# Last edge layer: 24 of 1612 tiles of source rows fetched row by row by ScalarE instead of gathered by GpSimd

### What is the reference?

```python
def _gcn_forward(x, edge_index, edge_weight, W, b, gamma, beta):
    ...
    xw = x @ W
    msgs = xw[src] * norm[:, None]
    out = jax.ops.segment_sum(msgs, dst, num_segments=n) + b
    ...
    return jax.nn.relu(out)
```

### Which lines change?

Tiles 94, 158, ..., 1566 of the last edge layer are no longer gathered by GpSimd. ScalarE loads their source indices and brings in each row with a copy of its own, into slots 34 and 35 by turns; it waits for the tile before the last of its own to be used. SyncE waits for these rows too before it announces their group. The slot table is built with five more operations of VectorE; tile 30 goes to slot 34 in all layers and, as in the first three layers tiles 94, 158, ..., is still gathered by GpSimd, into slot 34 or 35.

```diff
-SLOTS = RING + 2
+SLOTS = RING + 4
+APART, APART_AT = 64, 30
+HAS_APART = -(-(TILES - APART_AT) // APART)
...
             then(v.tensor_tensor(slot_i, slot_i, last_i, ALU.add))
+            then(v.tensor_scalar(turn_i, tile_t, APART.bit_length() - 1, 1, op0=ALU.arith_shift_right,
+                                 op1=ALU.bitwise_and))
+            then(v.tensor_scalar(last_i, tile_t, APART - 1, None, op0=ALU.bitwise_and))
+            then(v.tensor_scalar(last_i, last_i, float(APART_AT), None, op0=ALU.is_equal))
+            then(v.scalar_tensor_tensor(out=last_i, in0=turn_i, scalar=float(RING + 2 - APART_AT % RING),
+                                        in1=last_i, op0=ALU.add, op1=ALU.mult))
+            then(v.tensor_tensor(slot_i, slot_i, last_i, ALU.add))
...
+def apart(t):
+    return t % APART == APART_AT
+
+def slot_of(t):
+    return RING + 2 + t // APART % 2 if apart(t) else t % RING
+
+def gathered_on_pool(layer, t):
+    return not by_row(t) and not (layer == 3 and apart(t) and t >= APART)
...
-        for u in range(GRP):
-            t = GRP * g + u
-            if not by_row(t):
+        for t in range(GRP * g, GRP * g + GRP):
+            if gathered_on_pool(layer, t):
                 pool.indirect_dma_start(
-                    out=rows[:, t % RING, :], out_offset=None, in_=table[:, :],
+                    out=rows[:, slot_of(t), :], out_offset=None, in_=table[:, :],
...
+class ScalarRows:
...
+    def fetch(self, act, w, slot_free):
+        for k in range(1, HAS_APART):
+            at = P * (APART * k + APART_AT)
+            act.dma_start(self.src[:, k, :], w["src"][at:at + P].rearrange("(a e) -> a e", a=1)
+                          ).then_inc(self.listed, 16)
+        regs = [act.alloc_register(f"{self.name}_apart{r}") for r in range(16)]
+        act.wait_ge(self.listed, 16 * (HAS_APART - 1))
+        for k in range(1, HAS_APART):
+            if k >= 2:
+                act.wait_ge(slot_free, (APART * (k - 2) + APART_AT) // GRP + 1)
+            for r in range(P):
+                if r % 16 == 0:
+                    act.load(regs, self.src[0:1, k, r:r + 16])
+                node = act.snap(regs[r % 16], min_val=0, max_val=N - 1)
+                act.dma_start(self.rows[r:r + 1, RING + 2 + k % 2, :],
+                              self.table[bass.ds(node, 1), :]).then_inc(self.landed[k % 2], 16)
+        for k in range(2):
+            act.wait_ge(self.landed[k], 16 * P * len(range(2 - k, HAS_APART, 2)))
+
+    def wait(self, sp, g):
+        k = g * GRP // APART
+        if 1 <= k < HAS_APART and g == (APART * k + APART_AT) // GRP:
+            sp.wait_ge(self.landed[k % 2], 16 * P * ((k + 1) // 2))
...
             helper.wait(sp, g - 1)
+            if scalar_rows is not None:
+                scalar_rows.wait(sp, g - 1)
             sp.sem_inc(rows_ready, 1)
...
+        @block.scalar
+        def _(act):
+            scalar_rows.fetch(act, w, slot_free)
```

More of the change, by code:

```diff
@@ L886, in by_row @@
     return t % PERIOD == PERIOD - 1
+def apart(t):
[4 more added lines that the diff above has]
+    return not by_row(t) and not (layer == 3 and apart(t) and t >= APART)
 def gathered_count(layer, g):
-    tiles = [t for k in range(g % RING_GROUPS, GATHERS, RING_GROUPS) for t in range(GRP * k, GRP * k + GRP)
-             if not by_row(t)]
-    return 16 * (layer * len(tiles) + sum(t < GRP * g + GRP for t in tiles))
+    of = [range(GRP * k, GRP * k + GRP) for k in range(g % RING_GROUPS, GATHERS, RING_GROUPS)]
+    return 16 * (sum(gathered_on_pool(l, t) for l in range(layer) for tiles in of for t in tiles)
+                 + sum(gathered_on_pool(layer, t) for tiles in of for t in tiles if t < GRP * g + GRP))
 def gather_rows(pool, sh, layer, table, rows, slot_free):
@@ L902, in gather_rows, with __init__ @@
             pool.wait_ge(slot_free, g - RING_GROUPS + 1)
-        for u in range(GRP):
-            t = GRP * g + u
-            if not by_row(t):
+        for t in range(GRP * g, GRP * g + GRP):
+            if gathered_on_pool(layer, t):
                 pool.indirect_dma_start(
-                    out=rows[:, t % RING, :], out_offset=None, in_=table[:, :],
+                    out=rows[:, slot_of(t), :], out_offset=None, in_=table[:, :],
                     in_offset=bass.IndirectOffsetOnAxis(ap=sh.src_all[:, t:t + 1], axis=0),
                 ).then_inc(sh.gathered[g % RING_GROUPS], 16)
+class ScalarRows:
+    def __init__(self, sb, sem, name, table, rows):
+        self.src = sb(f"{name}_apart_src", [1, HAS_APART, P], I32)
+        self.listed = sem(f"{name}_apart_listed")
+        self.landed = [sem(f"{name}_apart_landed{k}") for k in range(2)]
+        self.name, self.table, self.rows = name, table, rows
+    def fetch(self, act, w, slot_free):
[20 more added lines that the diff above has]
+            sp.wait_ge(self.landed[k % 2], 16 * P * ((k + 1) // 2))
 class RowByRow:
@@ L955, in wait, with pace_gathers @@
             sp.wait_ge(self.landed[k % 2], 16 * P * (k // 2 + 1))
-def pace_gathers(sp, sh, layer, used, slot_free, rows_ready, helper, w):
+def pace_gathers(sp, sh, layer, used, slot_free, rows_ready, helper, w, scalar_rows=None):
     helper.begin(sp, w)
@@ L2287, in convolution_edges @@
         helper = RowByRow(sb, sem, "l3", sh.table3, rows)
+        scalar_rows = ScalarRows(sb, sem, "l3", sh.table3, rows)
         flat = rows[:].rearrange("p r c -> p (r c)")
@@ L2301, in _ @@
             sp.dma_start(w_all[:], sh.w_dram).then_inc(w_in, 16)
-            pace_gathers(sp, sh, 3, summed, slot_free, rows_ready, helper, w)
+            pace_gathers(sp, sh, 3, summed, slot_free, rows_ready, helper, w, scalar_rows)
             sp.wait_ge(w_in, 16)
```

### What did one profiled run look like?

How to read it: one execution, slowest core, us unless ns; L and a number is a source line. 1 busy time by engine, 2 the same in 40 slices (tenths; PEclk the granted TensorE clock), 3 DMA queues, 4 the chain that set the end, 5 groups by cost and what they waited for, 6 DMA issues and landing times. The chain is left out here.

```text
span 8887.1 us, 210619 instructions
## 1 busy us (share of the span) xinstructions
PE 5039.5 (57%) x27621; PEld 4088.1 (46%) x27622; DVE 4686.8 (53%) x17831; ACT 1898.2 (21%) x9775; POOL 6169.1 (69%) x6430
## 2 busy tenths in 40 slices
PE   4666666666756666666626666666664444444443
PEld 3555555555644444444426565666653222222222
DVE  5555555555455555555565555555554444444445
ACT  1222222222122222222234444444431000000000
POOL 2777777777177777777727777777765777777772
PEclk7555555555755555555558888878886555555555
DMA  3222222222122222222232222222222111111112
GB/s 123 64 64 64 64 64 64 65 64 63 52 65 65 65 65 65 65 65 65 63 78 68 69 69 69 69 69 69 69 72 65 54 54 54 54 54 54 54 54 75
DMA packets 441864, 578.52 MB, mean 65 GB/s; under 512 B 139603, under 2 KB 331129, under 8 KB 440701
## 3 DMA queue, kind: packets, MB, share of 16 engines
q0 software_dynamic: 204992, 437.00, 18.6%
q10 hardware_dynamic: 135531, 79.84, 3.0%
q1 hardware_dynamic: 100886, 57.80, 2.5%
HBM read 541.08 MB, written 33.08 MB: 65 GB/s over the span
## 5 line engine op out<-in xcount | busy, mean ns | idle before, releaser
L906 POOL DMA_INDIRECT rows<-table_rows,src_all x3174 | 3010.0, 948 | 979.6 <-issue 967.4
L906 POOL DMA_INDIRECT rows<-table,src_all x1587 | 1539.2, 970 | 569.5 <-issue 483.7
L906 POOL DMA_INDIRECT rows<-x,src_all x1587 | 1545.7, 974 | 483.8 <-issue 483.8
L989 DVE TENSOR_TENSOR acc<-acc,out 128x129 f32 (+2 forms) x6012 | 1688.8, 281 | 169.5 <-PE out L2324 0.8
L2324 PE MATMUL out<-rows,S 128*32 x4008 | 918.7, 408 | 1081.2 <-SPq L976 1020.1
L2324 PEld LDWEIGHTS out<-rows,S 128*32 128x32 f32 x4008 | 562.0, 156 | 1437.7 <-issue 1314.3
L2030 PE MATMUL per_base<-S,still 128*128 128x128 f32 x4016 | 671.8, 320 | 736.3 <-issue 467.0
L1146 PE MATMUL out<-rows,S 128*128 x4008 | 1016.7, 433 | 113.5 <-DVE S L1176 67.5
L1624 PE MATMUL out<-rows,S 128*64 x4008 | 984.6, 426 | 163.1 <-DVE S L1667 105.1
L2030 PEld LDWEIGHTS per_base<-S,still 128*128 128x128 f32 x4016 | 589.7, 225 | 803.6 <-issue 638.2
L1146 PEld LDWEIGHTS out<-rows,S 128*128 128x128 f32 x4008 | 875.9, 322 | 157.4 <-issue 155.6
(11 more groups left out here) (318 smaller groups left out, 5683.7 us busy)
## 6 DMA issues: line engine op xcount, KB each, us to landing
rows<-table SPq DMA_DIRECT2D x3200, 0.5 KB
rows<-table_rows SPq DMA_DIRECT2D x3200, 0.5 KB
rows<-x SPq DMA_DIRECT2D x3200, 0.5 KB
rows<-table_rows SPq DMA_DIRECT2D x3200, 0.5 KB
rows<-table_rows,src_all POOLq DMA_INDIRECT x3174
types<-types_tiled ACTq DMA_DIRECT2D x506, 64.0 KB
l_rel_rows<-rel_tiled ACTq DMA_DIRECT2D x1010, 32.0 KB
rows<-table,src_all POOLq DMA_INDIRECT x1587
```

What stands on the lines that cost most here:

```text
L906: pool.indirect_dma_start(out=rows[:, t % RING, :], out_offset=None, in_=table[:, :], in_offset=bass.IndirectOffsetOnAxis(ap=sh.src_all[:, ...
L989: ins = v.tensor_tensor(to, to, out[0:rows, m % 2, u, 0:width], ALU.add)
```

### How long did it take before?

| | before |
|---|---|
| median of 3 runs | 8886.03 us |
| the profiled execution: its own time, its span | 8888.99 us, 8887.1 us |
| GpSimd busy | 6169.1 us (69%) |
| TensorE busy: multiplying, loading weights | 5039.5 us (57%), 4088.1 us (46%) |
| VectorE busy | 4686.8 us (53%) |
| ScalarE busy | 1898.2 us (21%) |

### Did it help?

Change in run time: -0.37%.

| | before | after |
|---|---|---|
| median | 8885.27 us (7 runs, 8878.99 to 8887.5) | 8851.52 us (7 runs, 8846.39 to 8861.67) |
| ratio, 95% interval | | 0.9963, 0.9951 to 0.9975 |
| the profiled execution: its own time, its span | 8888.99 us, 8887.1 us | 8846.39 us, 8844.7 us |
| GpSimd busy | 6169.1 us | 6131.4 us |
| TensorE multiplying | 5039.5 us | 5033.6 us |

The kernel became faster by 33.8 us in the median; the interval of the ratio stands for 22 to 44 us. The profiled execution after was the fastest of its seven, and the one before (8888.99 us) was slower than all seven that stand in the median before, so not all of what separates the two traces (42.4 us of span) belongs to the change.

A forecast was written before the change was run, and what follows sets the result against it. The prediction took GpSimd's unbroken list of gathers to bound the last edge layer. From 8886 us it subtracted 30 for 24 gathers and added 2 for setup, giving 8858 us, range 8850 to 8884.

The forecast's parts named there:

- What bounds the stage: Last edge layer: GpSimd issues gathers without other waits, 1.25 us a tile, so the layer lasts as long as its list.
- The saving of 24 x 1.25 = 30 us: Last edge layer: 24 of GpSimd's 1587 gathers go, each worth 1.25 us, saving 30 us.
- The setup, 1 to 2 us more: Early in the kernel: the new slot arithmetic adds five small VectorE operations, costing some 1 to 2 us.
- ScalarE keeps up: Last edge layer: ScalarE needs about 55 us for a tile of 128 rows, within GpSimd's period of 77.5 us.
- the dearer case: ScalarE's copies in the last edge layer: issues of 327 instead of 225 ns, 0.53 us a row, still fitting.
- The rival: Last edge layer: shared issuing slows SyncE's round by 13 to 84.3 us, about 9024 us in all; slower had chance 0.15.
- The sum: Whole kernel: 8886 us less 30 for the gathers plus 2 for setup gives 8858 us, range 8850 to 8884.

The follow-up runs named there:

- second comparison: The changed kernel measured once more with no edit, beside the kernel before: 8857.39 us against 8883.12, ratio 0.997 (0.9957 to 0.9982).

### Why was the prediction right?

The main cause of the outcome: in the last edge layer GpSimd's unbroken list of gathers sets the time, and the change took 24 of its 1587 gathers away. The list took 1983.0 and 1983.8 us in two traces of the kernel before and 1957.0 and 1957.4 us in two of the changed one, 26.0 to 26.4 us less. With the gathers put back on GpSimd and the new slots kept, the kernel took 8886.8 us, 1.0007 (0.9998 to 1.0017) of the time before: no gain. With 23 gathers left out and nobody copying it took 8857.79 us, as the changed kernel beside it did (8857.39). Measured against the kernel with the same slots and all gathers, the changed one is 29.4 us faster (8886.8 and 8857.39) and its list 28.6 to 29.0 us shorter (1986.0 against 1957.4 and 1957.0).

**What bounds the stage.** The prediction said that GpSimd's gathers bound the last layer and that the rest waits for them. It held after the change as well: between 7100 and 8600 us GpSimd waits for nothing but its own 0.30 us between gathers, and 721.9 of TensorE's 799.4 idle us end when SyncE announces rows.

The Trainium skill, DMA: Bandwidth & Descriptors, section "Issuing engines are not separate DMA queues", says that transfers started by ScalarE, SyncE or GpSimd run on the same 16 DMA engines, so that a second issuing engine saves only the time on the sequencer that starts them. By that rule, the trace agrees: that time is what was saved here, since the DMA engines were 0.19 busy in this layer before and 0.21 after (between 7100 and 8600 us), and GpSimd's issuing was not hidden behind anything.

**The saving of 24 x 1.25 = 30 us.** The gathers came off as forecast, but 3.6 to 4.0 us of the 30 come back, because the gathers that remain are a little further apart: 1.2503 and 1.2508 us before (1983.0 and 1983.8 over 1586), 1.2529 and 1.2531 us after (1957.0 and 1957.4 over 1562). The prediction put this term at nothing: it had the distance unchanged. Where those 2 to 3 ns come from is not settled. The new slots without copies gave 1.2522 us in both traces, so with these slots the copies account for about 1 ns, 1.4 us of the list; the rest was there without them. Yet copies added to the kernel before, with its old slots, gave 1.2528 us. Each is one trace and a difference of 3 us in the list, and from the chip of these experiments no trace of the kernel before is on record, so neither part is shown.

**The setup, 1 to 2 us more.** The first gather of all starts at 193.7 to 195.9 us in the four traces with the five more VectorE operations and at 190.6 to 193.4 us in the four without, 194.9 against 192.2 us in the mean: 2.7 us. The five operations themselves, forecast at 1 to 2 us, took 1.6 us in the trace of the changed kernel, from the start of the first at 95.36 us to the next instruction at 96.92; the rest of the 2.7 us is no more than traces of one kernel differ by (193.4 and 191.7).

**ScalarE keeps up.** The prediction let ScalarE bring a tile of 128 rows in 55 us, 0.43 us a row, worked out from SyncE's pace, with 0.53 us a row as the dearer case. Measured were 61.7 us (123.46 us for 256 rows, 0.48 us a row), inside the 77.5 us that it may take. The estimate was too fast because it took its pace from 16 copies that SyncE issues between two loads of node numbers, and left the load out. As the changed kernel's last layer begins, SyncE takes mostly 0.42 us from one copy to the next, but 1.7 us once in 16 copies, across a load; ScalarE takes 0.38 us and, once in 16, 1.7 us. The bound held, so the miss cost nothing.

**The rival.** It said that the copies of ScalarE and SyncE slow each other, so that each of SyncE's issues takes 327 instead of 225 ns, SyncE becomes the bound and the kernel takes 9024 us; it had a chance of 0.15. SyncE's issues stayed at a median of 225 ns, its first round at 69.52 us (69.59 before), and with the copies added on top of the kernel before the time was 8883.13 us beside 8883.12. The rival fell.

**The sum.** It put the time at 8858, 28 us less than before, range 8850 to 8884; measured were 8851.5 and, in a second comparison, 8857.4 us. What the traces account for is 30 us less, 3.6 to 4.0 back and 2.7 of setup, so 23 to 24 us. The second comparison measured 25.7 us (8857.39 against 8883.12), with an interval from 16 to 38. The first measured 33.8, with an interval from 22 to 44, so it holds 24 too. The sum's own terms promised 4 to 5 us more than the traces account for. That 8851.5 us still stayed 1.5 us inside the range, and that the second time came within 1 us of the sum, is partly luck: the medians of the kernel before alone moved from 8885.3 to 8883.1 us, those of the changed one by 5.9 us. The trace behind the first one begins the last layer 17.8 us earlier than its partner, but in the second pair of traces the changed kernel begins it 2.8 us later (6745.0 against 6742.2). Seven of the eight traces begin it within 6741 to 6748 us, whatever the kernel; 6729.6 is that one trace's own. Those 17.8 us are therefore not counted as a gain of the change.

**What stays open.** The first layer's list took 2006 to 2011 us in the five traces of kernels with the new slot table or with ScalarE's copies and 2015 to 2022 us in the three without either, though nothing was removed from it. The larger ring alone (2019.4 us) gives no shorter list. The chip is a rival as well: four of the five come from one chip, two of the three from another, and no trace of the kernel before is on record from the first. The time shows no such difference: the kernels with all 1587 gathers took 8883 to 8887 us in the median. In these traces the third layer's list mostly goes the other way: it is 2032 to 2039 us in four of the five and 2026 to 2031 in the three, so the two lists together take 4041 to 4050 us in seven of the eight traces. Only the first trace of the changed kernel has a short first list (2006.1) and no longer third one (2028.0), 4034 us together, and that makes up most of its 17.8 us. Why the two lists move against each other was not tried.

### What carries over to other kernels?

When one engine issues work without a pause and another stage only waits for it, count its list: an item taken off is worth close to its pitch, the time from one item to the next (of 1.25 us here 1.08 to 1.10 were left, as the other items became a little slower), if the engine that takes it over finishes inside the period and the data need not be there earlier. Size the helper by its pace per item over one period (61.7 of 77.5 us here; about one tile in 51 would fill ScalarE, an estimate: 61.7 us hold 49 gathers, and ScalarE's own tile and SyncE's share come on top), not by its busy share, which shows zero for an engine that only issues copies. And compare stage by stage before crediting a whole difference of two traces to a change: 17.8 of 42.4 us here came ahead of the stage that the change shortens and did not come again in a second trace.

### What did the runs show of the hardware?

- A gather of 128 rows costs GpSimd 948 ns and 0.30 us of pause; the same 128 rows of 512 bytes by single copies with the address from a register cost ScalarE 61.7 us of issuing, 219 ns for the issue itself and 0.48 us from one to the next in the mean: 0.38 us mostly, 1.7 us across the load of the next 16 node numbers. ScalarE was about 50 times slower a tile and still paid, because it was idle.
- ScalarE and SyncE issued single-row copies side by side, one every 0.48 and one every 0.54 us, and neither issue became longer: 219 and 225 ns in the median.
- ScalarE's issues reached 536 ns at the longest, SyncE's 282. Only 192 of ScalarE's 3072 were over 400 ns: the first copy after each load of node numbers.
